# Five weighing rounds instead of six in a fused four-head attention

## The chip, the cores and the metric

The kernel runs on one core of a Trainium2 chip. The metric is the device time of one execution in microseconds (us), as the median of several runs. Engines are named as in the profile: PE is TensorE (matmuls) with its weight loads PEld, DVE is VectorE, ACT is ScalarE, POOL is GpSimd, and SP issues DMAs.

## The reference

Two layers run one after the other over 2048 rows of 128 numbers. Each layer is a layer norm, an attention, a second block (attention and a mixture of experts) as a gate, and a residual. The part that matters here is the attention inside the second layer's gate: four heads of width 32 whose keys and values are shared by the heads, over all 2048 rows, with no mask.

```python
def _L1_ffn_ref(X, g1, g2, Wq, Wkc, Wvc, Wo, Wr, expert_bias, ...):
    nx = _rmsnorm(X, g1)
    Q = (nx @ Wq.T).reshape(B, S, H, dk).transpose(0, 2, 1, 3)
    Kc = nx @ Wkc.T
    Vc = nx @ Wvc.T
    scores = jnp.einsum('bhsd,btd->bhst', Q, Kc) * scale
    attn = jax.nn.softmax(scores, axis=-1)
    out = jnp.einsum('bhst,btd->bhsd', attn, Vc)
    out = out.transpose(0, 2, 1, 3).reshape(B, S, d) @ Wo.T
    X = X + out
    ...
```

## The kernel before, in words

The rows are cut into 16 tiles of 128. The four-head attention works on one query tile `i` after the other (0 to 15). Within a tile it steps through 16 slots `t`, one for each key tile. Each engine has its own program, written out by hand, and waits for the others by semaphores; the order within an engine is fixed by the loops named `shared_tile` (one for each engine) and by constants that say at which slot a piece of work comes.

For every slot PE makes one transposed scores matmul (`scores_t`, L1858: key tile by 4 heads x 128 queries) and one maxima matmul for a coming query tile (`maximum`, L1848). The maxima matmuls alternate between two PSUM banks; DVE reduces each to one maximum for each row (`maximum`, L1005), and PE writes a bank again only when DVE has read it. When the 16 reduces of a query tile are in, which happens in slot 8, `cut_maximum` (L1012 to L1016) turns them into a rounded part (the copy in L1014) and the difference to it (L1016). PE turns those into rows in slot 11 (`turn_maxima`, L1838).

ACT takes the scores of two slots at a time, a pair, and writes their exponentials to a buffer `pm` of eight pairs (`probabilities`, L1395). PE then weighs the values with them in rounds (`weigh`, L1870): the key tiles 3r, 3r+1, 3r+2 of round r go each to 32 columns of the array and 32 partitions of PSUM bank 6, and the fourth 32 columns take a matmul with ones (L1877), which adds up a sum of the same tiles' exponentials for the softmax's denominator. The four groups of array columns work side by side. An f32 matmul shows as two records of PE, here called two passes. The rounds stand at these slots:

```python
ROUNDS = [(0, 1, 2), (3, 4, 5), (6, 7, 8), (9, 10, 11), (12, 13, 14), (15,)]
PIECES = [(0, 1), (2, 3, 4), (5, 6, 7), (8, 9, 10), (11, 12, 13), (14, 15)]
ROUND_SLOT = (8, 8, 14, 14, 19, 19)
```

Slot 19 is slot 3 of the next query tile, so the last two rounds of a tile are worked there. `PIECES` are the key tiles whose exponentials are added before the ones matmul of a round. POOL adds the first five pieces into a ring of three buffers `sp` (`whole_sum`, L693 for the first two key tiles, L698 for the third). DVE adds the sixth, key tiles 14 and 15 (`last_sum`, L1022), in slot 1 of the next query tile. In that slot DVE's order is: the reduce of slot 1, the last sum, the reduces of slots 2 and 3, the query difference (`query_tile`, L1044), the division (`shared_divided`, L1038), the reduce of slot 4. After its sixth round ACT copies bank 6 (`sums`, L1402).

Preparation for the next stage is spread over the slots by `PREP`: at slot 2 in query tiles 1 to 4, 6, 8, 10, 12 and 14, at slots 5 and 9 in others. POOL also works the inverse roots (L566 to L569). No DMA runs in this stage apart from what was issued long before. After the 16 tiles the expert stage follows (L1988 and on).

Of the kernel before, what the change touches and what calls it, by code (L numbers as in the profile page):

```python
# [6 lines left out]
P = 128  # L7
T = 2048
NT = T // P
D = 128  # L10
F32 = mybir.dt.float32
F32R = mybir.dt.float32r
# [3 lines left out]
ALU = mybir.AluOpType  # L16
# [25 lines left out]
HM = 4  # L42
DM = D // HM
# [3 lines left out]
PAIRS = NT // 2  # L47
HELD = 8
PARTS = 3
ROUNDS = [(0, 1, 2), (3, 4, 5), (6, 7, 8), (9, 10, 11), (12, 13, 14), (15,)]  # L50
PIECES = [(0, 1), (2, 3, 4), (5, 6, 7), (8, 9, 10), (11, 12, 13), (14, 15)]
NR = len(ROUNDS)
POOL_PIECES = NR - 1
SUM_RING = 3
ROUND_SLOT = (8, 8, 14, 14, 19, 19)
MU = HM * T // 512
PREP = {(1, 2): ("s1", 0), (2, 2): ("s1", 1), (3, 2): ("s1", 2), (4, 2): ("s1", 3),
# [91 lines left out]

def round_of(t):  # L150

    return [r for r, tiles in enumerate(ROUNDS) if t in tiles][0]


def piece_of(t):

    return [p for p, tiles in enumerate(PIECES) if t in tiles][0]


def rounds_at(slot):  # L160

    return [r for r in range(NR) if slot == ROUND_SLOT[r]]

# [10 lines left out]
def bass_recurrent_two_layers(nc, A, out):  # L174
# [4 lines left out]
    with ExitStack() as ctx:  # L179
        def sb(name, shape, dt=F32):  # L180
            return ctx.enter_context(nc.sbuf_tensor(name, shape, dt))

        def sem(name):
            return ctx.enter_context(nc.semaphore(name))
# [31 lines left out]
        ones = sb("ones", [P, P])  # L216
# [81 lines left out]
        qkv = region.take(NT, D + 2 * DM)  # L298
# [14 lines left out]
        pm = region.take(HELD, 2 * HM * P)  # L313
# [63 lines left out]
        sum_step = sem("sum_step"); sum_ready = sem("sum_ready"); last_sum_ready = sem("last_sum_ready"); oT_ready = sem("oT_ready"); o_turned = sem("o_turned")  # L377
# [22 lines left out]
        def bank(n):  # L400
            return ps[:, n, :]
# [44 lines left out]
        for i in range(NT + 2):  # L446
# [18 lines left out]
            if i >= NT - 1:  # L465
                first = 0 if i == NT - 1 else 8 if i == NT else 12
# [58 lines left out]
        def _(pool):  # L525
            link = Link(pool, pool_step)
# [35 lines left out]
            def inverse_root(n, g, eps):  # L562

                r = each_group[g]
                pool.wait_ge(var_ready[n], TG * (g + 1))
                link(pool.tensor_tensor(msq[:, r], mv[:, r, 0], mv[:, r, 0], ALU.mult))  # L566
                link(pool.tensor_tensor(msq[:, r], msq[:, r], mv[:, r, 1], ALU.add))
                link(pool.tensor_scalar(vare[:, r], msq[:, r], eps, None, ALU.add))
                pool.tensor_tensor(rstd[:, r], vare[:, r], mhalf[:, r], ALU.pow).then_inc(rstd_ready[n], 1)  # L569
# [114 lines left out]

            def whole_sum(i, p, first):

                tiles = PIECES[p]
                o = sp[:, p % SUM_RING, :]
                held = lambda t: pm[:, t // 2 % HELD, t % 2 * HM * P:(t % 2 + 1) * HM * P]
                if not (first and p < SUM_RING):  # L690
                    pool.wait_ge(round_done, i * NR + p - SUM_RING + 1)
                pool.wait_ge(p_whole, i * PAIRS + tiles[1] // 2 + 1)
                ins = pool.tensor_tensor(o, held(tiles[0]), held(tiles[1]), ALU.add)  # L693
                if len(tiles) == 3:
                    ins.then_inc(sum_step, 1)
                    pool.wait_ge(sum_step, i * (POOL_PIECES - 1) + p)
                    pool.wait_ge(p_whole, i * PAIRS + tiles[2] // 2 + 1)
                    ins = pool.tensor_tensor(o, o, held(tiles[2]), ALU.add)  # L698
                ins.then_inc(sum_ready, 1)
# [3 lines left out]
            def low_rows(g):  # L703
                pool.wait_ge(xh_ready, g + 1)
                pool.tensor_tensor(xl[g], xnT[:, tokens(g)], xh[g].bitcast(F32), ALU.subtract).then_inc(xl_ready, 1)

            def shared_tile(i, parity, first=False, more=True):
                for p in range(POOL_PIECES):
                    whole_sum(i, p, first)
                if i in (6, 10, 14):  # L710
                    inverse_root(4, (i - 6) // 4, 1e-6)
                if i == 7:
                    low_rows(0)

            over_tiles(shared_tile)
            pool.memset(euler[:, :, :], math.e).then_inc(euler_ready, 1)
            low_rows(1)
# [3 lines left out]
            last = each_group[NG - 1]  # L721
# [7 lines left out]
        def _(dve):  # L729
            link = Link(dve, dve_step)  # L730
# [276 lines left out]
            def cut_maximum(i, parity):  # L1007

                high, low = (qtile2[:, parity, :, R_ROWS + n] for n in range(2))
                dve.wait_ge(mx_read, i * MU + MU)  # L1010
                dve.wait_ge(tile_ready, i + 1)
                dve.tensor_reduce(negm[:, :], mxp[:, :, :], AX.X, ALU.max, negate=True).then_inc(m_step, 1)  # L1012
                dve.wait_ge(m_step, i * MSTEPS + 1)
                dve.tensor_copy(high.bitcast(F32R), negm[:, :]).then_inc(m_step, 1)  # L1014
                dve.wait_ge(m_step, i * MSTEPS + 2)
                dve.tensor_tensor(low.bitcast(F32R), negm[:, :], high, ALU.subtract).then_inc(m_step, 1)  # L1016

            def last_sum(i):

                dve.wait_ge(round_done, i * NR + NR - SUM_RING)  # L1020
                dve.wait_ge(p_whole, i * PAIRS + PAIRS)
                dve.tensor_tensor(sp[:, (NR - 1) % SUM_RING, :], pm[:, (PAIRS - 1) % HELD, 0:HM * P],  # L1022
                                  pm[:, (PAIRS - 1) % HELD, HM * P:2 * HM * P], ALU.add).then_inc(last_sum_ready, 1)

            def shared_out(i):

# [24 lines left out]
            for stage, i in chunk_order:  # L1051
                if stage in steps:
                    steps[stage](i)
            cut_maximum(0, 0)

            def residual1(g):
# [76 lines left out]

            over_tiles(shared_tile)
            last_sum(NT - 1)
            router_weights(early_rows, rexp_ready, 2)

# [54 lines left out]
        def _(act):  # L1192
# [187 lines left out]

            def probabilities(i, k, first):
                act.wait_ge(st_filled, i * PAIRS + k + 1)
                if k >= HELD:
                    last = 2 * (k - HELD) + 1
                    act.wait_ge(round_done, i * NR + round_of(last) + 1)
                    act.wait_ge(sum_ready, i * POOL_PIECES + piece_of(last) + 1)
                elif not first:
                    last = 2 * (k + PAIRS - HELD) + 1
                    act.wait_ge(round_done, (i - 1) * NR + round_of(last) + 1)
                    if piece_of(last) < POOL_PIECES:  # L1390
                        act.wait_ge(sum_ready, (i - 1) * POOL_PIECES + piece_of(last) + 1)
                    else:
                        act.wait_ge(last_sum_ready, i)
                b = 2 + 2 * (k % 2)
                act.activation(pm[:, k % HELD, :], ps[:, b:b + 2, :].rearrange("p b c -> p (b c)"), ACT.Exp, scale=SCM).then_inc(p_whole, 1)  # L1395
# [111 lines left out]
        def _(pe):  # L1507
# [98 lines left out]
            def weigh(i, b, k, o):  # L1606
                pe.wait_ge(a_drained, k + 1)
                for j in range(b, min(b + 4, i + 1)):
                    ins = pe.matmul(o[:, 0:D], probT[:, k % 2, P * (j - b):P * (j - b + 1)], v[:, j, :],  # L1609
                                    start=(j == 0), stop=(j == i))  # L1610
                if b + 4 > i:
                    ins.then_inc(d_filled, 1)
# [250 lines left out]
            def weigh(i, r, first):  # L1863

                if r == 0 and not first:
                    pe.wait_ge(oT_ready, i)
                for t in ROUNDS[r]:
                    g = t % PARTS
                    pe.wait_ge(p_whole, i * PAIRS + t // 2 + 1)
                    pe.matmul(bank(6)[DM * g:DM * (g + 1), :], qkv[:, t, D + DM:D + 2 * DM],  # L1870
                              pm[:, t // 2 % HELD, t % 2 * HM * P:(t % 2 + 1) * HM * P],
                              start=(t < PARTS), stop=(t + PARTS >= NT), skip_group_check=True)
                if r < POOL_PIECES:
                    pe.wait_ge(sum_ready, i * POOL_PIECES + r + 1)
                else:
                    pe.wait_ge(last_sum_ready, i + 1)
                pe.matmul(bank(6)[DM * PARTS:P, :], ones[:, 0:DM], sp[:, r % SUM_RING, :], start=(r == 0), stop=(r == NR - 1),  # L1877
                          skip_group_check=True).then_inc(round_done, 1)

            def turn_rows(i):  # L1880
                pe.wait_ge(oT_ready, i + 1)
# [122 lines left out]
            for j in range(NCH):  # L2004
                for e in range(ES + 1):
# [4 lines left out]
                    if j == 0 and e in LAST_PREP:  # L2010
                        stage, g = LAST_PREP[e]
# [43 lines left out]
```

## Time and profile before

| | us |
|---|---|
| median of 3 runs (726.57 to 730.09) | 727.01 |
| the profiled execution | 730.43 |
| its span, first to last instruction | 727.7 |
| PE busy (4496 matmuls) | 643.6 |
| DVE busy | 498.0 |
| ACT busy | 347.8 |
| POOL busy | 322.7 |

The mean granted clock of TensorE is 0.945 of its full speed. The span is about 2.7 us shorter than the execution that it was taken from. Busy time is added up over stages with different limits; the four-head attention runs from about 342 to 624 us of the span. A busy PE counts pipelined matmuls, whose ends are modelled.

### The profile page before, as it was taken

What the parts mean: (1) busy time and instruction counts of PE and PEld (TensorE: products, weight loads), DVE (VectorE), ACT (ScalarE), POOL (GpSimd) and SP (SyncE); (2) the same over time, 40 slices, a digit from 0 to 9 for tenths busy, and PEclk for the clock granted to TensorE, in tenths of its full rate; (3) what the DMA queues carried; (4) which work ended last, traced back from release to release, by engine and by line L of the source; (5) the groups of instructions that cost most, each with busy time, mean ns of one, the idle gap of its engine ahead of it and who ended that gap; (6) DMA issues with size and microseconds to landing.
All of it is one profiled execution on the core that took longest, in us unless ns stands there. A gap on an engine that the chain in (4) does not pass through costs nothing.

```text
span 727.7 us, 12385 instructions
## 1 busy us (share of the span) xinstructions
PE 643.6 (88%) x4496; PEld 410.0 (56%) x4497; DVE 498.0 (68%) x1134; ACT 347.8 (48%) x585; POOL 322.7 (44%) x343
## 2 busy tenths in 40 slices
PE   3877999899759998877999999999999998798996
PEld 1465789767634665443555545454545543587885
DVE  7456444449474787687677787878787872678777
ACT  0442454346652555531556665665565656332221
POOL 6344400075053316412566676777676768123000
PEclk9987999999965999996899999999999999999999
DMA  9600112210000000000000000000000000000001
GB/s 309 258 1 24 50 45 60 55 55 5 1 0 1 2 2 3 2 2 0 1 1 1 0 2 1 1 1 0 1 1 1 0 1 1 1 1 14 1 15 29
DMA packets 16598, 17.30 MB, mean 24 GB/s; under 512 B 1696, under 2 KB 15008, under 8 KB 16160
## 3 DMA queue, kind: packets, MB, share of 16 engines
q1 hardware_dynamic: 15520, 14.48, 5.9%
q0 software_dynamic: 1024, 2.10, 0.9%
q8 instruction: 34, 0.56, 0.3%
q14 instruction: 20, 0.16, 0.1%
HBM read 11.34 MB, written 5.24 MB: 23 GB/s over the span
## 4 chain that ended last, share of the span: by engine, by line
PE 65%; DVE 21%; ACT 5%; issue 4%; POOL 2%; DMA 2%; SPq 0%; DVEq 0%; POOLq 0%; ACTq 0%
PE ps L1870 10%; PE ps L1848 8%; DVE region L1005 7%; PE ps L1858 5%; PE ps L1609 5%; PE ps L1592 4%; PE ps L1999 4%; PE ps L1656 3%; PE ps L1765 2%; PE ps L1988 2%; PE ps L1781 2%; PE ps L1990 2%; PE ps L1989 2%; PE ps L1646 2%; PE ps L1601 1%
## 5 line engine op out<-in xcount | busy, mean ns | idle before, releaser
L1005 DVE TENSOR_REDUCE region<-ps 128x1 f32<-128x512 f32 x256 | 168.1, 687 | 58.8 <-PE ps L1848 57.9
L1395 ACT ACTIVATE region<-ps 128x1024 f32<-128x1024 f32 x128 | 129.6, 1021 | 93.9 <-PE ps L1858 92.5
L693 POOL TENSOR_TENSOR region<-region 128x512 f32<-128x512 f32 x80 | 105.0, 1315 | 64.0 <-ACT region L1395 56.6
L1848 PE MATMUL ps<-kr,qmr 96*128 96x512 f32 x256 | 115.0, 457 | 12.6 <-DVE region L1005 8.8
L1858 PE MATMUL ps<-qmr,kr 98*128 98x512 f32 x256 | 111.2, 442 | 3.3 <-ACT region L1395 2.6
L1877 PE MATMUL ps<-region,ones 128*32 128x512 f32 x192 | 92.6, 603 | 2.6 <-DVE region L1022 2.6
L698 POOL TENSOR_TENSOR region<-region 128x512 f32<-128x512 f32 x64 | 82.1, 1283 | 28.8 <-ACT region L1395 24.9
L1870 PE MATMUL ps<-region 128*32 128x512 f32 x512 | 92.0, 599 | 0.1
L1848 PEld LDWEIGHTS ps<-kr,qmr 96*128 96x128 f32 x256 | 50.1, 197 | 55.7 <-DVE region L1005 51.5
L1858 PEld LDWEIGHTS ps<-qmr,kr 98*128 98x128 f32 x256 | 49.2, 194 | 51.0 <-issue 40.6
L1492 ACT ACTIVATE region<-ps 128x512 f32<-128x512 f32 x36 | 21.5, 597 | 62.5 <-PE ps L1990 62.5
L1609 PE MATMUL ps<-region 128*128 128x128 f32 x272 | 39.6, 296 | 9.7 <-ACT region L1249 9.7
L623 POOL DMA_INDIRECT region<-slots_out,slot x16 | 15.2, 947 | 65.0 <-DMA slots_out<-og 60.4
L1999 PE MATMUL ps<-e,region 128*128 128x128 f32 x288 | 39.8, 283 | 4.5 <-DVE region L1143 4.5
L1609 PEld LDWEIGHTS ps<-region 128*128 128x128 f32 x272 | 35.2, 203 | 13.9 <-ACT region L1249 13.7
L1154 DVE SCALAR_TENSOR_TENSOR xn<-ps,region,xn 128x128 f32<-128x128 f32 x144 | 40.3, 344 | 3.4 <-PE ps L1999 3.3
L1999 PEld LDWEIGHTS ps<-e,region 128*128 128x128 f32 x288 | 37.1, 195 | 9.6 <-DVE region L1143 8.0
L1870 PEld LDWEIGHTS ps<-region 128*32 128x32 f32 x512 | 18.6, 109 | 42.1 <-issue 39.5
L1249 ACT ACTIVATE region<-ps 128x512 f32<-128x512 f32 (+3 forms) x40 | 20.0, 531 | 43.4 <-PE ps L1601 43.1
L1143 DVE TENSOR_TENSOR region<-region,ps 128x512 f32<-128x512 f32 x36 | 24.6, 685 | 20.5 <-ACT region L1492 20.3
L1592 PE MATMUL ps<-region 128*128 128x512 f32 (+3 forms) x80 | 35.7, 584 | 3.2 <-ACT region L1237 2.5
L649 POOL TENSOR_SCALAR region<-region,mask 128x512 f32<-128x512 f32 x12 | 18.6, 1568 | 30.6 <-ACT region L1327 30.6
(280 smaller groups left out, 1199.4 us busy)
## 6 DMA issues: line engine op xcount, KB each, us to landing
region<-in_w SPq DMA_DIRECT2D x2, 2048.0 KB, 12.5
slots_in<-zeros SPq DMA_DIRECT2D x1, 1536.0 KB, 9.0
region<-slots_in SPq DMA_DIRECT2D x6, 256.0 KB, 2.9
slots_out<-og SPq DMA_DIRECT2D x6, 256.0 KB, 2.4
e<-in_e SPq DMA_DIRECT2D x1, 1152.0 KB, 15.7
x<-in_x SPq DMA_DIRECT2D x4, 256.0 KB, 3.6
out<-y SPq DMA_DIRECT2D x4, 256.0 KB, 2.3
e<-in_e SPq DMA_DIRECT2D x1, 576.0 KB, 16.6
```

Source lines behind the costliest of these rows:

```text
L693: ins = pool.tensor_tensor(o, held(tiles[0]), held(tiles[1]), ALU.add)
L698: ins = pool.tensor_tensor(o, o, held(tiles[2]), ALU.add)
L1005: dve.tensor_reduce(mxp[:, u // HM, u % HM:u % HM + 1], bank(b), AX.X, ALU.max).then_inc(mx_read, 1)
L1154: dve.scalar_tensor_tensor(out=a_, in0=bank(4 + n_ % 2)[:, t * P:(t + 1) * P], scalar=c_, in1=a_, op0=ALU.mult, op1=ALU.add).then_inc(e_re ...
L1395: act.activation(pm[:, k % HELD, :], ps[:, b:b + 2, :].rearrange("p b c -> p (b c)"), ACT.Exp, scale=SCM).then_inc(p_whole, 1)
L1592: pe.matmul(scores_of(i)[:, c:c + m], qT[:, P * i:P * (i + 1)], kT[:, c:c + m], start=True, stop=True).then_inc(score_done, 1)
L1609: ins = pe.matmul(o[:, 0:D], probT[:, k % 2, P * (j - b):P * (j - b + 1)], v[:, j, :], start=(j == 0), stop=(j == i))
L1848: pe.matmul(bank(4 + u % 2 if first else u % 2), qm[0:R_ROWS, parity, h * P:(h + 1) * P], kr[0:R_ROWS, c:c + 512], start=True, stop=True). ...
L1858: ins = pe.matmul(bank(2 + t % 4), kr[0:M_ROWS, t * P:(t + 1) * P], qr[0:M_ROWS, parity, :], start=True, stop=True)
L1870: pe.matmul(bank(6)[DM * g:DM * (g + 1), :], qkv[:, t, D + DM:D + 2 * DM], pm[:, t // 2 % HELD, t % 2 * HM * P:(t % 2 + 1) * HM * P], star ...
L1877: pe.matmul(bank(6)[DM * PARTS:P, :], ones[:, 0:DM], sp[:, r % SUM_RING, :], start=(r == 0), stop=(r == NR - 1), skip_group_check=True).th ...
L1999: ins = pe.matmul(bank(4 + n_ % 2)[:, t * P:(t + 1) * P], h1T[:, n_ % 2, t * P:(t + 1) * P], e2[:, e, :], start=True, stop=True)
```

## The change

Key tile 15 has no round of its own any more. Its exponentials are cut in three by columns (176, 168 and 168 of 512); each cut goes to one of the three value groups as an extra matmul at the end of round 4. The ones matmul of round 4 covers key tiles 11 to 15: POOL's fifth piece (11, 12, 13), to which DVE now adds key tile 14 and then key tile 15 in two dependent additions on the same buffer. The ring of sums runs on over the tiles, with five places a tile. The maxima are rounded by a maximum of the number with itself instead of a copy.

```diff
-ROUNDS = [(0, 1, 2), (3, 4, 5), (6, 7, 8), (9, 10, 11), (12, 13, 14), (15,)]
-PIECES = [(0, 1), (2, 3, 4), (5, 6, 7), (8, 9, 10), (11, 12, 13), (14, 15)]
+ROUNDS = [(0, 1, 2), (3, 4, 5), (6, 7, 8), (9, 10, 11), (12, 13, 14)]
+PIECES = [(0, 1), (2, 3, 4), (5, 6, 7), (8, 9, 10), (11, 12, 13)]
 NR = len(ROUNDS)
-POOL_PIECES = NR - 1
+LONE = NT - 1
+LONE_CUTS = [(0, 176), (176, 344), (344, 512)]
 SUM_RING = 3
-ROUND_SLOT = (8, 8, 14, 14, 19, 19)
+ROUND_SLOT = (8, 8, 14, 14, 19)
...
             def whole_sum(i, p, first):
-                tiles = PIECES[p]
-                o = sp[:, p % SUM_RING, :]
+                tiles, n = PIECES[p], i * NR + p
+                o = sp[:, n % SUM_RING, :]
...
-                if not (first and p < SUM_RING):
-                    pool.wait_ge(round_done, i * NR + p - SUM_RING + 1)
+                if n >= SUM_RING:
+                    pool.wait_ge(round_done, n - SUM_RING + 1)
...
-                dve.tensor_copy(high.bitcast(F32R), negm[:, :]).then_inc(m_step, 1)
+                dve.tensor_tensor(high.bitcast(F32R), negm[:, :], negm[:, :], ALU.max).then_inc(m_step, 1)
...
             def last_sum(i):
-                dve.wait_ge(round_done, i * NR + NR - SUM_RING)
+                n = i * NR + NR - 1
+                dve.wait_ge(sum_ready, n + 1)
                 dve.wait_ge(p_whole, i * PAIRS + PAIRS)
-                dve.tensor_tensor(sp[:, (NR - 1) % SUM_RING, :], pm[:, (PAIRS - 1) % HELD, 0:HM * P],
-                                  pm[:, (PAIRS - 1) % HELD, HM * P:2 * HM * P], ALU.add).then_inc(last_sum_ready, 1)
+                o = sp[:, n % SUM_RING, :]
+                link(dve.tensor_tensor(o, o, pm[:, LONE // 2, 0:HM * P], ALU.add))
+                dve.tensor_tensor(o, o, pm[:, LONE // 2, HM * P:2 * HM * P], ALU.add).then_inc(last_sum_ready, 1)
...
-                              start=(t < PARTS), stop=(t + PARTS >= NT), skip_group_check=True)
-                if r < POOL_PIECES:
-                    pe.wait_ge(sum_ready, i * POOL_PIECES + r + 1)
-                else:
+                              start=(r == 0), stop=False, skip_group_check=True)
+                pe.wait_ge(sum_ready, i * NR + r + 1)
+                if r == NR - 1:
+                    pe.wait_ge(p_whole, i * PAIRS + PAIRS)
                     pe.wait_ge(last_sum_ready, i + 1)
-                pe.matmul(bank(6)[DM * PARTS:P, :], ones[:, 0:DM], sp[:, r % SUM_RING, :], start=(r == 0), stop=(r == NR - 1),
-                          skip_group_check=True).then_inc(round_done, 1)
+                ins = pe.matmul(bank(6)[DM * PARTS:P, :], ones[:, 0:DM], sp[:, (i * NR + r) % SUM_RING, :], start=(r == 0),
+                                stop=(r == NR - 1), skip_group_check=True)
+                if r == NR - 1:
+
+                    for g, (a, b) in enumerate(LONE_CUTS):
+                        ins = pe.matmul(bank(6)[DM * g:DM * (g + 1), a:b], qkv[:, LONE, D + DM:D + 2 * DM],
+                                        pm[:, LONE // 2, HM * P + a:HM * P + b], start=False, stop=True, skip_group_check=True)
+                ins.then_inc(round_done, 1)
```

The waits of ACT's `probabilities` are rewritten for five rounds; pair 7 still waits for the last sum of the tile before. `link` marks an instruction and makes DVE wait for its end before the next one.

## Rows read from the trace of the kernel before

**Rows 1.** The page, busy time of PE over the span.

```profile
PE 643.6 (88%) x4496; PEld 410.0 (56%) x4497; DVE 498.0 (68%) x1134; ACT 347.8 (48%) x585; POOL 322.7 (44%) x343
```

**Rows 2.** Windows, tile 3: length, busy time and instructions by engine, clock, DMA.

```profile
395.00:413.00 18.00, 17.69 (x99) 9.18 (x100) 13.89 (x26) 11.12 (x17) 11.72 (x9) 1.00 0.00 1
```

**Rows 3.** Chain that ended last, tile 3: start, length, what.

```profile
398.31 0.41 PE ps L1870
...
399.87 0.70 DVE region L1005
```

**Rows 4.** Timeline, tile 3 (two POOL rows apart): start, length, engine, line.

```profile
395.97 0.68 DVE L1022 TENSOR_TENSOR region<-region 128x512 f32<-128x512 f32 x1
396.31 1.48 POOL L693 TENSOR_TENSOR region<-region 128x512 f32<-128x512 f32 x1 [2.45 <-ACT region L1395]
397.27 0.62 PE L1877 MATMUL ps<-region,ones 128*32 128x512 f32 x1
397.72 0.59 PE L1877 MATMUL ps<-region,ones 128*32 128x512 f32 x1
...
397.96 0.28 DVE L1044 TENSOR_TENSOR region<-region 128x128 fp32r<-128x128 f32 x1
...
398.58 0.59 PE L1877 MATMUL ps<-region,ones 128*32 128x512 f32 x1
399.10 0.50 PE L1858 MATMUL ps<-qmr,kr 98*128 98x512 f32 x1
...
588.86 1.83 POOL L693 TENSOR_TENSOR region<-region 128x512 f32<-128x512 f32 x1 [2.09 <-ACT region L1395]
...
L693 POOL TENSOR_TENSOR region<-region x80: 1264/1276/1835, 339.8 to 617.3; 128x512 f32<-128x512 f32 x80
```

The last of these is the line's own row: shortest, median and longest in ns.

**Rows 5.** Timeline, tile 5, POOL and DVE; the last row is of tile 13.

```profile
431.11 2.70 POOL L693 TENSOR_TENSOR region<-region 128x512 f32<-128x512 f32 x2 [2.45 <-ACT region L1395]
...
432.56 1.41 DVE L1044 TENSOR_TENSOR region<-region 128x128 fp32r<-128x128 f32 x1
...
434.09 1.96 DVE L1005 TENSOR_REDUCE region<-ps 128x1 f32<-128x512 f32 x3
...
573.50 1.40 DVE L1044 TENSOR_TENSOR region<-region 128x128 fp32r<-128x128 f32 x1
```

**Rows 6.** Timeline, the maxima's rounding in tiles 3 and 14, DVE and POOL.

```profile
403.59 0.95 DVE L1014 CAST region<-region 128x4 fp32r<-128x4 f32 x1
404.57 0.17 DVE L1016 TENSOR_TENSOR region<-region 128x4 fp32r<-128x4 f32 x1
405.05 1.98 DVE L1005 TENSOR_REDUCE region<-ps 128x1 f32<-128x512 f32 x3 [0.31 <-PE ps L1848]
...
596.77 1.29 POOL L698 TENSOR_TENSOR region<-region 128x512 f32<-128x512 f32 x1
596.96 1.12 DVE L1016 TENSOR_TENSOR region<-region 128x4 fp32r<-128x4 f32 x1
```

**Rows 7.** Chain that ended last, tile 5.

```profile
430.76 0.68 DVE region L1022
431.45 1.20 DVE region L1005 x2
432.65 1.32 DVE region L1044
433.97 0.20 DVE region L1038
```

**Rows 8.** Timeline of tile 15 and of the stage's end; the last row is the chain's.

```profile
604.75 0.72 DVE L1022 TENSOR_TENSOR region<-region 128x512 f32<-128x512 f32 x1 [2.78 <-ACT region L1395]
605.64 1.04 POOL L569 TENSOR_TENSOR rstd<-vare,mhalf 128x4 f32<-128x4 f32 x1
...
623.00 0.68 DVE L1022 TENSOR_TENSOR region<-region 128x512 f32<-128x512 f32 x1
...
623.73 1.90 PE ps L1877 x2
```

More of the change, by code:

```diff
@@ L150, in round_of @@
 def round_of(t):
-    return [r for r, tiles in enumerate(ROUNDS) if t in tiles][0]
+    return min(t // PARTS, NR - 1)
 def piece_of(t):
@@ L695, in whole_sum @@
                     ins.then_inc(sum_step, 1)
-                    pool.wait_ge(sum_step, i * (POOL_PIECES - 1) + p)
+                    pool.wait_ge(sum_step, i * (NR - 1) + p)
                     pool.wait_ge(p_whole, i * PAIRS + tiles[2] // 2 + 1)
@@ L707, in shared_tile @@
             def shared_tile(i, parity, first=False, more=True):
-                for p in range(POOL_PIECES):
+                for p in range(NR):
                     whole_sum(i, p, first)
@@ L1382, in probabilities @@
                 act.wait_ge(st_filled, i * PAIRS + k + 1)
[L1383 to L1388, printed above, removed]
+                if not first:
+                    last = 2 * k + 1
                     act.wait_ge(round_done, (i - 1) * NR + round_of(last) + 1)
-                    if piece_of(last) < POOL_PIECES:
-                        act.wait_ge(sum_ready, (i - 1) * POOL_PIECES + piece_of(last) + 1)
+                    if last < LONE:
+                        act.wait_ge(sum_ready, (i - 1) * NR + piece_of(last) + 1)
                     else:
@@ L1870, in weigh @@
                     pe.matmul(bank(6)[DM * g:DM * (g + 1), :], qkv[:, t, D + DM:D + 2 * DM],
-                              pm[:, t // 2 % HELD, t % 2 * HM * P:(t % 2 + 1) * HM * P],
-                              start=(t < PARTS), stop=(t + PARTS >= NT), skip_group_check=True)
-                if r < POOL_PIECES:
-                    pe.wait_ge(sum_ready, i * POOL_PIECES + r + 1)
-                else:
-                    pe.wait_ge(last_sum_ready, i + 1)
-                pe.matmul(bank(6)[DM * PARTS:P, :], ones[:, 0:DM], sp[:, r % SUM_RING, :], start=(r == 0), stop=(r == NR - 1),
-                          skip_group_check=True).then_inc(round_done, 1)
+                              pm[:, t // 2, t % 2 * HM * P:(t % 2 + 1) * HM * P],
+                              start=(r == 0), stop=False, skip_group_check=True)
+                pe.wait_ge(sum_ready, i * NR + r + 1)
+                if r == NR - 1:
+                    pe.wait_ge(p_whole, i * PAIRS + PAIRS)
+                    pe.wait_ge(last_sum_ready, i + 1)
+                ins = pe.matmul(bank(6)[DM * PARTS:P, :], ones[:, 0:DM], sp[:, (i * NR + r) % SUM_RING, :], start=(r == 0),
[5 more added lines that the diff above has]
+                ins.then_inc(round_done, 1)
             def turn_rows(i):
```

## The prediction, made before the changed kernel was run

> **What bounds the kernel now.** The page gives the scale: PE is busy for 643.6 us, 88% of the span [rows 1]. PE is also busy for 17.69 of 18.00 us in tile 3's stretch, at a clock of 1.00, the 2.4 GHz level [rows 2]. A busy PE need not be a full PE, so the chain of waits comes next. In tile 3 it runs through both passes of the sixth round (0.41 us for the first), the next scores matmul, and a VectorE reduce of 0.70 for which PE then stands still [rows 3]. So two engines hand the chain to and fro: PE in rounds, DVE between them, where two maxima banks let PE run only two reduces ahead. Anything added to either engine ahead of a hand-over counts.
>
> The timeline of tile 3 shows the place of the change [rows 4]. DVE's last sum starts at 395.97. POOL's first addition of the tile starts 0.34 later and lasts 1.48, where such an addition has a median of 1.276: POOL stood still for 0.20, until about 396.51, 0.14 before DVE's record ends. So a DVE addition with both inputs in SBUF and a POOL addition exclude each other. The other order shows too: DVE's query difference lasts 0.28 in tile 3 [rows 4] but 1.41 in tile 5, where it starts at 432.56 and ends 0.16 after POOL's second addition (431.11 + 2.70 = 433.81) [rows 5]; in tile 14 a 128x4 difference that begins 0.19 after a POOL addition lasts 1.12 instead of 0.17 [rows 6].
>
> Two kinds of tile matter. In nine (1 to 4, 6, 8, 10, 12, 14) PE has preparation in slot 2 and POOL's first addition stands alone, as in tile 3 (tile 14, the last of them, holds the longest such addition, 1.83) [rows 4]. In five (5, 7, 9, 11, 13) there is none, POOL runs two additions without a break, the query difference is held up each time (first at 432.56, last at 573.50) [rows 5], and the chain goes through DVE: last sum 0.68, two reduces 1.20, the held-up query difference 1.32, the division 0.20 [rows 7].
>
> **The change part by part.**
> *PE, what goes.* The sixth round's two passes are on the chain [rows 3], and each starts 0.43 after the one before [rows 4]: 0.86 a tile. Three cuts of at most 176 columns come in, one to a group of 32 array columns. A pass over 512 columns takes 0.43 [rows 4], so by proportion a cut's pass takes 0.15 and two take 0.30; the bounds are 0 and 0.43 a pass. They run beside the ones matmul of round 4, which is in the fourth group. Had the sum been ready, PE would gain 0.86 - 0.30 = 0.56 a tile, 8.4 us over fifteen tiles.
>
> *DVE, what comes.* The last sum becomes two dependent additions. The second is one more of 0.68 [rows 4]. When the first has ended at 396.65, POOL, which had been standing still, has had the port since 396.51; its record ends at 396.31 + 1.48 = 397.79. By the query difference a held-up DVE instruction works from 0.12 before POOL's end (433.81 - (433.97 - 0.28)), so the second addition ends at 397.79 - 0.12 + 0.68 = 398.35. Bounds: it waits for nothing and ends at 397.36, or it also waits for a next POOL addition (rivals).
>
> The Trainium skill's page "SBUF — State Buffer" (section "A bandwidth-pool intuition that's wrong") reports a start about 115 ns after the holder's end, for a POOL transfer behind a DVE copy. As an estimate by it, 14 tiles would each lose 0.24 more, and the sum below would be 11.1 us instead of 7.8. Here the query difference begins before POOL's record ends [rows 5], and the sum goes by that.
>
> *The new wait on PE.* Round 4's ones matmul now waits for both additions; behind it in PE's queue are the cuts, the next scores and all maxima. After a last sum PE starts 0.05 later (623.68 to 623.73) [rows 8], here at 398.40. Its second pass starts 0.45 later (397.27 to 397.72) and the next scores 0.52 after that (398.58 to 399.10) [rows 4]: 399.37, where it was 399.10. The gain of 0.56 has become a loss of 0.27. DVE isn't later still: it has two reduces (1.20) and two short operations (0.20 each) after 398.35, to 399.95, and the reduce that it does next comes from PE 0.77 after the scores (399.10 to 399.87) [rows 3, 4], at 400.14. Nine tiles: 2.4 us.
>
> *The five tiles on DVE's path.* The last sum starts at 430.76. POOL's first addition ends near 431.11 + 1.48 = 432.59, the second DVE addition at 433.15. The reduces take it to 434.35. The query difference, held up before, now finds POOL's second addition just over (it waits for the port until about 433.02 and lasts 1.27, to 434.29), so it and the division cost 0.20 each: 434.75. PE's way is later: ones at 433.20, scores at 434.17, the next reduce at 434.94, where it began at 434.09 [rows 5, 7]. That is 0.85 each, 4.3 for five. The 1.1 that the difference no longer waits is spent in here.
>
> *Tile 15 and the end.* In tile 15 the last sum at 604.75 is followed by POOL's inverse root at 605.64, which feeds ScalarE [rows 8]. A second addition from about 605.5 to 606.2 holds it until about 606.05: 0.4 (bounds 0 and 0.68). The very last sum stands on the chain with PE waiting behind it [rows 8]; POOL is done, so it costs 0.68, say 0.7. The cuts there hide beside the ones matmul.
>
> *Maxima without a copy.* The rounding lasts 0.95 at 403.59, the difference of the same shape behind it 0.17 [rows 6]: I take it that the copy waits for a POOL addition. The replacement has two SBUF inputs, like the difference behind it, which lasted 1.12 in tile 14, where it was the one that met a POOL addition. So the pair ends with POOL's addition either way: 0. DVE's next reduce waits 0.31 for PE after it [rows 6], so even a pair 0.78 shorter gains nothing. The upper bound is a rival.
>
> *The rest, at nothing.* With five rounds the ring of three sums lets POOL's second addition of a tile go without round 4 of the tile before; ScalarE's exponentials set its start in any case, and POOL has 6.3 us idle in the 18.00 of a tile [rows 2]. Were that cover gone, 0.6 a tile could come back. The exponentials' waits stay on rounds long done. No DMA moves and no SP queue is passed. Two more weight loads a tile (six for the cuts, four go) lie under passes.
>
> **The sum.** 2.4 + 4.3 + 0.4 + 0.7 = 7.8 us. The profiled execution took 730.43 (2.7 around the span) and would take 738.2. It stands 3.4 above the median of 727.01, which becomes 734.8, 1.1% slower.
>
> **The rivals.**
> 1. *Faster: the second addition is not kept waiting, nor the query difference after it.* It decides if POOL's first addition asks later than 0.71 after the first DVE addition's start, or if the port isn't given up between the two. The sum is then ready at 397.36 and the cuts end the round: nine tiles gain 0.56 each, the five 0.15 (there PE's reduce comes at 433.93), tile 15 nothing, the end loses 0.7. That is -5.1: 721.9. Against it: POOL asks 0.34 after in both kinds of tile. If only the port changes hands otherwise, DVE reaches the query difference during POOL's two additions and is held there: 0.22 in the nine, 0.65 in the five, +6.3 with the ends, still slower. Chance 0.11.
> 2. *Slower still in the five tiles.* Two POOL additions without a break may both go first. The second DVE addition then ends at 433.81 + 0.56 = 434.37 and the reduce starts at 436.16, 2.07 late: 5 x 2.07 + 2.4 + 1.1 = 13.9, 740.9. No row shows an instruction waiting across such a pair from the start. For: POOL's two records touch. Chance 0.13.
> 3. *The maxima pair is caught twice.* The copy's end and the difference's start stand 0.03 apart, and POOL's next addition is as close. If the difference loses, it takes 0.95 more, less the 0.31 of slack: 0.64 x 13 = 8.3 more, 743.1. Against: the new form is no longer than the old. Chance 0.06.
> 4. *POOL lets go earlier than its record says*, by 0.3 more. The nine tiles are then even, the five lose 0.55: 3.9 in all, 730.9. The query difference speaks against it. Chance 0.12, half of it on either side of 0.5%.
>
> **How the numbers follow.** The forecast keeps 0.58, 0.04 of it below 730.6. About 0.5% (3.6 us) is what a measurement here can tell from no change. Slower: 0.54 + 0.13 + 0.06 + 0.06 = 0.79. Same: 0.04 + 0.06 = 0.10. Faster: 0.11. The range leaves out rivals 1 and 3 (0.17) and reaches from below rival 4 to above rival 2, with the held-up addition's bounds: 727 to 742.
>
> **What would show it.** Right: two last sums a tile on DVE, the second near 1.7 us long in the fourteen tiles that have it beside POOL; PE idle or "DVE L1022" ahead of the ones matmul about 1.1 us after round 4's start; the next scores 0.3 (nine tiles) and 1.0 (five) later; the rounding still near 0.95; query differences all 0.3 or so. Wrong: second additions of 0.68 with the next scores 0.5 earlier in the nine tiles, which is rival 1; second additions near 3 us in the five, rival 2; differences of 1.1 behind the rounding, rival 3. A sum that is late while the tile's period stays is what I would have read wrongly about the hand-over.

## The result and the profile after

The changed kernel takes 736.38 us, median of 26 runs (729.80 to 739.52), against 729.27 for the kernel before on the same chips (26 runs, 720.69 to 732.72): a ratio of 1.0111, 95% interval 1.0086 to 1.0136. It is slower by 1.1%. A ratio here leaves out executions more than 1.5% above the fastest of their kernel, so it is not the quotient of the medians; in run 12 below that leaves six executions of twelve, and the median of all twelve, 728.27, is 0.1% under the 729.22 of before.

The profiled execution of after has a span of 728.3 us, hardly more than the 727.7 of before. Two rows of each timeline show why the spans can't be set against each other. They are DVE's negated maximum of query tiles 0 and 14, first before, then after:

```profile
351.49 0.17 DVE L1012 TENSOR_REDUCE region<-region 128x4 f32<-128x16 f32 x1
...
596.55 0.17 DVE L1012 TENSOR_REDUCE region<-region 128x4 f32<-128x16 f32 x1
```

```profile
343.49 0.17 DVE L1013 TENSOR_REDUCE region<-region 128x4 f32<-128x16 f32 x1
...
596.29 0.17 DVE L1013 TENSOR_REDUCE region<-region 128x4 f32<-128x16 f32 x1
```

The after execution came to tile 0 8.0 us sooner, and hardly anything that the change touches lies ahead of that; runs 9 and 10 below, whose work up to there is the same as that of after, came there at 352.11 and 353.88, so this is the spread of the earlier stages (mean granted clock up to there 0.92 in after, 0.90 in before). From tile 0 to tile 14 it then took 252.80 us, where before took 245.06: 7.74 more, at a granted clock of 1.00 in both. Everything below is measured by this stretch, and by the ratio where there is one. A tile's period is the time from one such row to the next, and the stretch holds fourteen of them.

The page of after, busy time over the span and the costliest group of the ones matmul [rows 1]:

```profile
PE 637.1 (87%) x4528; PEld 406.2 (56%) x4529; DVE 516.3 (71%) x1150; ACT 347.6 (48%) x585; POOL 325.6 (45%) x343
...
L1876 PE MATMUL ps<-region,ones 128*32 128x512 f32 x160 | 77.6, 598 | 9.8 <-DVE region L1026 9.8
```

PE does less (6.5 us) in a longer stretch. Ahead of the ones matmul it is idle for 9.8 us in all (3.47 of it at the stage's end), and what ends that time is L1026, the second addition of the last sum. DVE's busy time is 18.3 longer, though sixteen additions of 0.68 are 10.9: the rest is waiting inside the records, less what the query difference no longer waits.

The timeline of after in tile 3, DVE, POOL and PE (start, length, engine, line) [rows 4]:

```profile
388.58 0.68 DVE L1025 TENSOR_TENSOR region<-region 128x512 f32<-128x512 f32 x1
388.92 1.48 POOL L694 TENSOR_TENSOR region<-region 128x512 f32<-128x512 f32 x1 [2.45 <-ACT region L1394]
...
389.30 1.65 DVE L1026 TENSOR_TENSOR region<-region 128x512 f32<-128x512 f32 x1
...
391.10 0.59 PE L1876 MATMUL ps<-region,ones 128*32 128x512 f32 x1 [0.20 <-DVE region L1026]
```

The chain of waits of the same stretch [rows 3]:

```profile
389.30 1.66 DVE region L1026
390.96 0.14 issue
391.10 0.34 PE ps L1876
391.44 0.15 PE ps L1881 x3
391.59 0.53 PE ps L1876
392.12 0.43 PE ps L1857
...
392.82 0.70 DVE region L1006
```

The two additions have the same shape and inputs of the same kind, but one lasts 0.68 and the other 1.65. POOL's addition, which asked 0.34 after the first one began, has the port until near 390.40, and the second ends 0.55 after POOL's record. Only then does PE start the ones matmul, 0.14 later. PE's idle row (0.20) is not the whole loss: the values' passes of round 4 ran alone, where the ones matmul should have been beside them. The cuts' passes put 0.15 on the chain between its two passes.

In tile 5, which has no preparation in slot 2 [rows 5, 7]:

```profile
424.43 3.14 POOL L694 TENSOR_TENSOR region<-region 128x512 f32<-128x512 f32 x2 [2.44 <-ACT region L1394]
...
424.80 1.65 DVE L1026 TENSOR_TENSOR region<-region 128x512 f32<-128x512 f32 x1
...
426.60 0.59 PE L1876 MATMUL ps<-region,ones 128*32 128x512 f32 x1 [0.89 <-DVE region L1026]
...
427.57 0.28 DVE L1047 TENSOR_TENSOR region<-region 128x128 fp32r<-128x128 f32 x1
427.77 0.28 DVE L1041 TENSOR_TENSOR region<-region 128x128 f32<-128x128 f32 x1
428.32 1.97 DVE L1006 TENSOR_REDUCE region<-ps 128x1 f32<-128x512 f32 x3 [0.27 <-PE ps L1847]
```

POOL's two records together last 3.14 where before they lasted 2.70: DVE's waiting addition worked between them (the first of the two ends at 425.90, DVE's addition at 426.45). The query difference, 1.41 before, is 0.28, and the next reduce waits for PE (0.27), not for DVE.

The rounding of the maxima in tile 3 and its pair in tile 14, DVE [rows 6]:

```profile
396.54 0.95 DVE L1015 TENSOR_TENSOR region<-region 128x4 fp32r<-128x4 f32 x1
397.52 0.17 DVE L1017 TENSOR_TENSOR region<-region 128x4 fp32r<-128x4 f32 x1
398.01 1.98 DVE L1006 TENSOR_REDUCE region<-ps 128x1 f32<-128x512 f32 x3 [0.32 <-PE ps L1847]
...
596.69 1.14 DVE L1017 TENSOR_TENSOR region<-region 128x4 fp32r<-128x4 f32 x1
```

The rounding lasts 0.95 as before, with 0.32 of waiting for PE behind it, where before had 0.31.

Tile 15 and the stage's end, DVE, POOL and PE [rows 8]:

```profile
604.48 0.72 DVE L1025 TENSOR_TENSOR region<-region 128x512 f32<-128x512 f32 x1 [2.78 <-ACT region L1394]
605.37 1.45 POOL L570 TENSOR_TENSOR rstd<-vare,mhalf 128x4 f32<-128x4 f32 x1
...
623.16 0.68 DVE L1025 TENSOR_TENSOR region<-region 128x512 f32<-128x512 f32 x1
623.88 0.69 DVE L1026 TENSOR_TENSOR region<-region 128x512 f32<-128x512 f32 x1
...
624.72 0.59 PE L1876 MATMUL ps<-region,ones 128*32 128x512 f32 x1 [3.47 <-DVE region L1026]
...
625.88 0.80 PE L1993 MATMUL ps<-first_rows,ehl 128*128 128x512 f32 x1
```

POOL's inverse root ends 2.34 after the start of tile 15's first addition (before: 1.93), and at the end PE starts 1.56 after the start of the last sum (before: 0.73). The last row is the first matmul of the expert stage. Before had it here:

```profile
625.57 0.80 PE L1988 MATMUL ps<-first_rows,ehl 128*128 128x512 f32 x1
```

It comes 2.72 after the start of the last sum where it came 2.57, so of the 0.83 by which PE's release is later only 0.15 reaches the expert stage in these two executions. In before the granted clock fell to 0.50, the 1.2 GHz level, under the two passes of the sixth round, which are 0.84 apart; in after the first passes are 0.42 apart at 1.00, and the clock fell behind them. Where it is 1.00 in both forms, in runs 8 and 5 below, the two distances are 1.71 and 2.50: 0.8.

### The profile page after: what moved, and what is told of

Its sections match the earlier page's. It is cut to its first block, busy times and chain, and to the rows that moved or that the text cites. A ratio compares the mean times of both kernels' runs of the same rounds, so it can differ in the third digit from the quotient of the medians.

```text
span 728.3 us, 12481 instructions
## 1 busy us (share of the span) xinstructions
PE 637.1 (87%) x4528; PEld 406.2 (56%) x4529; DVE 516.3 (71%) x1150; ACT 347.6 (48%) x585; POOL 325.6 (45%) x343
## 4 chain that ended last, share of the span: by engine, by line
PE 62%; DVE 25%; ACT 5%; issue 5%; DMA 2%; POOL 1%; SPq 0%; DVEq 0%; ACTq 0%; POOLq 0%
PE ps L1869 8%; PE ps L1847 7%; DVE region L1006 7%; PE ps L1857 5%; PE ps L1608 4%; PE ps L1591 3%; PE ps L2004 3%; DVE region L1026 3%; PE ps L1655 3%; PE ps L1764 2%; PE ps L1876 2%; PE ps L1993 2%; PE ps L1780 2%; PE ps L1995 2%; PE ps L1994 2%
## 5 line engine op out<-in xcount | busy, mean ns | idle before, releaser
L694 POOL TENSOR_TENSOR region<-region 128x512 f32<-128x512 f32 x80 | 107.1, 1341 | 61.9 <-ACT region L1394 60.1
L1847 PE MATMUL ps<-kr,qmr 96*128 96x512 f32 x256 | 116.6, 466 | 11.2 <-DVE region L1006 7.3
L699 POOL TENSOR_TENSOR region<-region 128x512 f32<-128x512 f32 x64 | 82.1, 1282 | 36.5 <-ACT region L1394 32.6
L1876 PE MATMUL ps<-region,ones 128*32 128x512 f32 x160 | 77.6, 598 | 9.8 <-DVE region L1026 9.8
L1869 PE MATMUL ps<-region 128*32 128x512 f32 x480 | 79.3, 600 | 0.1
L1591 PE MATMUL ps<-region 128*128 128x512 f32 (+3 forms) x80 | 33.5, 552 | 3.2 <-ACT region L1240 2.5
L1869 PEld LDWEIGHTS ps<-region 128*32 128x32 f32 x480 | 15.3, 109 | 32.7 <-issue 30.8
```

What stands on the lines that cost most here:

```text
L1591: pe.matmul(scores_of(i)[:, c:c + m], qT[:, P * i:P * (i + 1)], kT[:, c:c + m], start=True, stop=True).then_inc(score_done, 1)
L1847: pe.matmul(bank(4 + u % 2 if first else u % 2), qm[0:R_ROWS, parity, h * P:(h + 1) * P], kr[0:R_ROWS, c:c + 512], start=True, stop=True). ...
L1876: ins = pe.matmul(bank(6)[DM * PARTS:P, :], ones[:, 0:DM], sp[:, (i * NR + r) % SUM_RING, :], start=(r == 0), stop=(r == NR - 1), skip_gro ...
```

## The experiments

The theory to be tested: the change is slower because the second addition meets POOL's first addition, and PE waits for it; the order of PE's work in five rounds is by itself faster. The rivals were that the new rounding, the one more DVE operation as such, or the place of POOL's work alone explain the time. The table has all figures; "stretch" is tile 0 to tile 14 as above, at a granted clock of 1.00 in every run. Runs 6, 7 and 10 were executed once and have no ratio.

| run | built on | stretch, us | ratio to before (95%) |
|---|---|---|---|
| before | | 245.06 | |
| after | | 252.80 | 1.0111 (1.0086 to 1.0136) |
| 1 copy back | after | 252.96 | 1.0112 (1.0057 to 1.0166) |
| 2 POOL behind the sum | after | 250.64 | 1.0112 (1.0072 to 1.0152) |
| 3 idle addition | before | 248.75 | 1.0062 (1.0030 to 1.0094) |
| 4 one addition | after | 240.20 | 0.9916 (0.9882 to 0.9950) |
| 5 POOL behind the division | after | 243.20 | 0.9998 (0.9971 to 1.0025) |
| 6 one cut | after | 253.33 | |
| 7 one cut | run 5 | 246.48 | |
| 8 POOL behind the division | before | 244.29 | 1.0003 (0.9979 to 1.0027) |
| 9 POOL's additions apart | after | 239.67 | 0.9935 (0.9913 to 0.9957) |
| 10 one wait | after | 252.35 | |
| 11 runs 9 and 10 together | after | 239.28 | 0.9886 (0.9864 to 0.9909) |
| 12 one cut | run 11 | 244.50 | 0.9944 (0.9905 to 0.9982) |

**Run 1, the rounding as a copy again.**

```diff
-                dve.tensor_tensor(high.bitcast(F32R), negm[:, :], negm[:, :], ALU.max).then_inc(m_step, 1)
+                dve.tensor_copy(high.bitcast(F32R), negm[:, :]).then_inc(m_step, 1)
```

> The changed kernel with the copy put back for the rounding of the maxima. Theory (the second addition is held by POOL's first addition and PE waits for it): the rounding plays no part, so the stretch from tile 0's negated maximum to tile 14's stays at 252.8 us (within 0.3), the rounding lasts about 0.95 as it does with the maximum, and the time is the changed kernel's, about 1.1% above before. Rival (the new rounding costs): the stretch falls by 0.2 or more a tile, 3 us and more.

The stretch changes by 0.16 us: the rounding has no part in the result, in either form.

**Run 2, POOL's first addition behind the tile before's last sum.**

```diff
+                if p == 0 and i > 0:
+                    pool.wait_ge(last_sum_ready, i)
```

> The changed kernel, but POOL's first addition of a tile waits until DVE's last sum of the tile before is done, so that the port is free for the second addition. Theory: the second addition lasts 0.68 instead of 1.65, the nine tiles with work in slot 2 gain about 0.55 against before (period 16.85 instead of 17.4 in tiles 2 to 4), the five others about 0.15, the stretch falls from before's 245.1 to about 239.5, and the whole is 0.5 to 0.7% faster than before. Rival 1 (the second addition's own 0.68 on DVE is what is lost, whoever has the port): the stretch stays within 2 us of the changed kernel's 252.8. Rival 2 (POOL, started later, becomes the bound): second additions of 0.68 but a stretch above 245.

The time stayed and the hold moved. The timeline of run 2 in tile 3, DVE and POOL; the last row is the division in tile 14:

```profile
391.86 0.69 DVE L1028 TENSOR_TENSOR region<-region 128x512 f32<-128x512 f32 x1
...
392.68 2.56 POOL L696 TENSOR_TENSOR region<-region 128x512 f32<-128x512 f32 x2 [3.65 <-DVE region L1028]
...
394.03 1.36 DVE L1043 TENSOR_TENSOR region<-region 128x128 f32<-128x128 f32 x1
...
592.79 0.45 DVE L1043 TENSOR_TENSOR region<-region 128x128 f32<-128x128 f32 x1
```

The second addition is 0.69 now, as the theory said. But POOL's two additions, later and without a break, catch the division (1.36 instead of 0.28), which also has both inputs in SBUF. I had overlooked it: the theory counted the operations that were held before, not those that could be. DVE then comes late to its next reduce, and that takes back most of what PE gained. The tiles bear it out: tile 1, which has no division, and tile 14, where it is hardly caught, are 0.66 and 0.91 shorter than in after; the other twelve differ by less than 0.1 each. The stretch of 239.5 that the theory gave was missed. It lies above 245, as the second rival had it, but not for that rival's reason: what the chain of tile 3 goes through is the held-up division (1.29), not POOL's sums.

**Run 3, one more addition on DVE in the kernel before,** over constants into a buffer that nobody reads; no one waits for it.

```diff
+                dve.wait_ge(last_sum_ready, i + 1)
+                link.mark(dve.tensor_tensor(spare[:, :], *(e13[:, e:e + 2, :].rearrange("p e d -> p (e d)") for e in (0, 2)), ALU.add))
```

> The kernel before (six rounds) with one more DVE addition of the same shape behind the last sum, over constants and into a buffer that nobody reads; PE is released by the first addition as before. It computes something beside the reference's work and leaves nothing out. Theory: the added one is held too (about 1.65), the nine tiles lose under 0.15 each because PE's round covers DVE, the five lose about 0.65 each: the stretch grows by 3 to 4.5 us, about half of the change's 7.7. Rival 1 (DVE's time alone): the stretch grows by the change's full 7.7 or more. Rival (only PE's wait counts): it grows by under 1.

This addition is held as long (1.66) and costs 3.7 us: about 0.1 in each of the nine tiles and 0.5 to 0.6 in the five. So of the 7.74 about half comes even where PE needn't wait for it, 2.8 of the 3.7 in the five tiles where DVE was on the path [rows 7].

**Run 4, the changed kernel without its second addition.** The exponentials of key tile 15 are left out of the denominators.

```diff
-                link(dve.tensor_tensor(o, o, pm[:, LONE // 2, 0:HM * P], ALU.add))
-                dve.tensor_tensor(o, o, pm[:, LONE // 2, HM * P:2 * HM * P], ALU.add).then_inc(last_sum_ready, 1)
+                dve.tensor_tensor(o, o, pm[:, LONE // 2, 0:HM * P], ALU.add).then_inc(last_sum_ready, 1)
```

> The changed kernel without DVE's second addition: key tile 15 is left out of the softmax's denominators. Theory: the sum is ready when PE needs it, so the nine tiles gain 0.55 each against before, the five, where the query difference is held up by POOL again (1.4), gain nothing (0.1 at most): the stretch comes to 239 to 241, 0.6 to 0.8% faster than before. Rival 2 (the cuts cost more on PE than by their columns): the stretch stays at 244 or above though the sum is early.

The stretch falls to 240.20, 4.9 under the kernel before. Five rounds with the three cuts are worth that much, and the second addition where it stands costs 12.6, or 0.90 a tile. The gain is all in the nine tiles; the five are as long as before, as was expected, but POOL holds the division there in four of them (1.38 to 1.39) and the query difference in tile 9 alone (1.43).

**Run 5, both POOL additions behind the division.**

```diff
+                if p == 0 and i == 1:
+                    pool.wait_ge(last_sum_ready, 1)
+                if p == 0 and i > 1:
+                    pool.wait_ge(om_ready, i - 1)
```

> The changed kernel, but POOL's first addition of a tile waits until DVE's division in slot 3 is done (in tile 1, which has none, until the last sum is). Theory, mended after the run in which POOL waited for the last sum alone: what POOL holds up is whichever two-input DVE operation meets it, the second addition, the query difference or the division; with all three out of its way the nine tiles come to a period about 0.57 below before's (16.8 in tiles 2 to 4), the five to about 0.15 below (16.7), the stretch to 238.5 to 240, and the whole to 0.5 to 0.8% faster than before. Rival 1 (DVE's own extra 0.68 is the loss): the stretch stays above 247. Rival 2 (POOL started 1.6 us later is late for rounds 0 and 1): PE waits for POOL's sums in slot 8, and the stretch stays above 244.

No DVE operation of slots 1 to 3 is held now (0.69, 0.28, 0.28), and the stretch is 9.6 shorter than after. It is 243.20, not below 240, since POOL has become late. Its timeline and PE's in run 5:

```profile
396.86 2.52 POOL L698 TENSOR_TENSOR region<-region 128x512 f32<-128x512 f32 x2 [5.23 <-DVE region L1045]
399.46 1.28 POOL L703 TENSOR_TENSOR region<-region 128x512 f32<-128x512 f32 x1
...
400.50 0.61 PE L1873 MATMUL ps<-region 128*32 128x512 f32 x3
400.79 0.62 PE L1880 MATMUL ps<-region,ones 128*32 128x512 f32 x1
```

Round 1's sum ends at 400.74 and its ones matmul starts 0.29 after the value passes that it should run beside. The theory held for DVE. POOL being late, the second rival's cause, takes 0.3 to 0.4 in ten of the fourteen tiles (against run 9 below, where it is in time), though the stretch stays under the 244 that this rival named. The rounding in slot 8 is held longer too (1.22 where it was 0.95, in tile 3), but DVE's next reduce still waits for PE behind it.

**Runs 6 and 7, one cut of 512 columns instead of three,** in the changed kernel and in run 5.

```diff
-LONE_CUTS = [(0, 176), (176, 344), (344, 512)]
+LONE_CUTS = [(0, 512)]
```

> The changed kernel with key tile 15 in one piece of 512 columns in the first value group instead of three cuts. Theory: since the ones matmul of round 4 waits for the sum and ends last, the spreading gains nothing as the kernel stands: the stretch stays at 252.8 within 1 us. Rival (the cuts are what the round costs): it grows by 0.5 a tile, 7 us and more.

> The kernel in which POOL waits for the division, with key tile 15 in one piece of 512 columns. Theory: with the sum in time the cuts end the round, so one piece costs what the sixth round cost: the nine tiles lose 0.5 to 0.6 each against the same kernel with three cuts, the stretch comes to 244 to 245.5. Rival: the stretch stays within 1 us of that kernel's.

In the changed kernel the three cuts save 0.5 us of the stretch, next to nothing. In run 5, where the sum is in time, they save 3.3, more than I had expected: one cut makes the nine tiles 4.2 longer together, and tiles 5, 9 and 13 0.3 shorter each. The spreading is worth something only when PE's passes, not the sum, end the round.

**Run 8, run 5's edit in the kernel before.**

> The kernel before (six rounds) with the same wait of POOL for DVE's division. Theory: PE's two rounds cover DVE in the nine tiles, so nothing is gained there; in the five the query difference is no longer held, and PE then sets the pace, 0.15 each: the stretch falls from 245.1 to 244.0 to 244.6, the time is unchanged within 0.3%. Rival (POOL's place alone is worth the gain, with or without the change): the stretch falls to 241 or less.

The stretch is 0.8 us shorter, and the ratio shows no difference: POOL's place alone is not what makes run 5 faster than after.

**Run 9, POOL's two additions apart:** the first beside DVE's two PSUM reduces, the second behind the division.

```diff
+                if p == 0 and i > 0:
+                    pool.wait_ge(last_sum_ready, i)
+                if p == 1 and i > 1:
+                    pool.wait_ge(om_ready, i - 1)
```

> The changed kernel with POOL's first addition of a tile waiting for the tile before's second DVE addition and its second one for the division (om): the first then runs beside DVE's two PSUM reduces, which did not hold it in any run so far, and the second follows the division. Theory (the five-round order is worth its 0.56 a tile as long as no DVE operation with two SBUF inputs meets a POOL addition and POOL's own additions come in time): second addition 0.69 long, query difference 0.28, division 0.2, no wait of PE on POOL ahead of round 1's ones; periods of tiles 2 to 4 near 16.85 us (17.4 in the kernel before), stretch of fourteen tiles 239.3 us (238.5 to 240.5; kernel before 245.1, both additions behind the division 243.2), so the whole 0.6% to 0.8% below the kernel before. Rival (POOL is late again whatever the order, because the two additions apart end no earlier than both behind the division): stretch above 242, whole within 0.3% of the kernel before.

The stretch and the ratio came as expected: 239.67, 5.4 under the kernel before, and 0.9935. Against what was expected, the query difference meets POOL's end a little (0.45 instead of 0.28, in tile 3), which costs nothing there, as DVE still waits 0.13 for PE behind the division. This place of POOL was not tried in the kernel before; but run 4, with POOL where it was, has 4.9 of the 5.4.

**Run 10, the ones matmul of round 4 waiting for the second addition alone.**

```diff
-                pe.wait_ge(sum_ready, i * NR + r + 1)
                 if r == NR - 1:
-                    pe.wait_ge(p_whole, i * PAIRS + PAIRS)
                     pe.wait_ge(last_sum_ready, i + 1)
+                else:
+                    pe.wait_ge(sum_ready, i * NR + r + 1)
```

> The changed kernel with the ones matmul of round 4 waiting for the second addition's semaphore alone; the two other waits there, which it implies, are gone. Theory (PE's 0.14 between the second addition's end and its start is the price of three waits one after the other): the gap falls to 0.05, stretch of fourteen tiles 251.4 us (0.1 less in each). Rival (the gap belongs to the hand-over itself): gap 0.14 again and a stretch of 252.5 to 253.1.

The chain of run 10 in tile 3:

```profile
382.27 1.67 DVE region L1026
383.94 0.04 issue
383.98 0.34 PE ps L1876
```

The gap is 0.04 instead of 0.14, so it is the price of the two waits that had long been met. The stretch gives back 0.45 and not 1.4: the periods of tiles 2 to 14 are 0.06 shorter each, and tile 1's is 0.33 longer in this execution. So the gap is shown, and its worth is nearer 0.06 a tile; in tile 3 the way from the ones matmul to the next scores is 0.03 longer (1.05 for 1.02).

**Run 11, runs 9 and 10 together.**

> The two edits before together. Theory: with the sum in time PE has slack ahead of round 4's ones, so the single wait adds nothing to what POOL's place gives: stretch 239.3 us, within 0.3 of the run with POOL's place alone. Rival (the three waits cost PE 0.1 a tile even when all are met): stretch 1.0 to 1.4 us shorter than that run.

The timeline of run 11 in tile 3, DVE, PE and POOL:

```profile
376.25 0.68 DVE L1029 TENSOR_TENSOR region<-region 128x512 f32<-128x512 f32 x1
...
376.97 0.69 DVE L1030 TENSOR_TENSOR region<-region 128x512 f32<-128x512 f32 x1
...
377.72 0.62 PE L1880 MATMUL ps<-region,ones 128*32 128x512 f32 x1
377.80 1.28 POOL L698 TENSOR_TENSOR region<-region 128x512 f32<-128x512 f32 x1 [3.65 <-DVE region L1030]
...
378.42 0.46 PE L1885 MATMUL ps<-region 128*32 128x176 f32 x6
```

The additions follow each other unheld, PE starts the ones matmul 0.06 after the second, and POOL begins behind it. The stretch is 239.28, 0.39 under run 9, a little more than the 0.3 that the theory allowed: the single wait adds nothing in the nine tiles, as it had it, and 0.06 in each of the five, and the rival's 1.0 to 1.4 did not come. The median is 722.39, 1.1% under the kernel before. The stretch accounts for 0.8% (5.8 of 729); the rest of the distance to run 9 lies outside the stretch, and no run tells whether it is more than the spread of the other stages. This version is faster than both kernels.

**Run 12, run 11 with one cut** (the edit of run 6).

> The run with POOL's two additions placed apart and the single wait, with key tile 15 weighed in one pair of passes over all 512 columns in one group of the array instead of three cuts of 168 to 176 columns over three groups. With both additions behind the division this cost 0.24 a tile. Theory (with the sum in time, PE's passes end the round, so what a cut is longer than the ones matmul beside it comes onto the chain): 0.25 to 0.56 a tile in the nine tiles (two passes of 0.43 take the place of two of 0.15), 0.2 to 0.3 in the five, stretch 243.0 to 245.5 us against 239.3, whole 0.5% to 0.9% slower than the run with three cuts. Rival (the passes lie beside those of the ones matmul whatever their width): stretch 239.0 to 239.8, whole the same.

The stretch is 244.50, 5.2 longer, and nearly all that five rounds had gained in it is gone. The chain of run 12 in tile 3:

```profile
380.81 0.17 PE ps L1880
380.98 0.67 PE ps L1885 x2
381.66 0.43 PE ps L1861
```

The wide passes put 0.67 on the chain. The nine tiles lose 0.58 each, just above the 0.56 that I gave as the most. The five lose nothing, which misses the 0.2 to 0.3 that I gave them.

## Why the prediction came out

It said 734.8 us, 7.8 more than the median it started from (1.1%), and the ratio says 1.1%. By its steps:

- **The second addition is held by POOL's first: right.** It lasts 1.65 or 1.66 in all fourteen tiles and ends 0.55 after POOL's record (predicted: 0.68 less 0.12, 0.56). Run 4 removes it, and the loss turns into a gain.
- **PE is released 0.05 later: mis-sized.** That term of the sum measured 0.14 to 0.15 (tile 3 and the end). I took it from a matmul with one wait [rows 8], and the new one has three; run 10 has one again, and 0.04. By the periods the nine tiles lose 0.35 instead of 0.27 and the five 0.92 instead of 0.85: 3.1 + 4.6 = 7.7, where 6.7 was forecast. Of the 0.08 a tile that is more, run 10 gives back 0.06. Two smaller errors behind the release cancel in tile 3, by luck: the next scores come 1.02 after the ones matmul where 0.97 was added up, and the reduce 0.70 after them where 0.77 was.
- **The five tiles: right in kind.** The addition takes the port between POOL's two, the query difference no longer waits, and PE comes later than DVE. Rival 2, both POOL additions first, would have shown a second addition near 3 us.
- **Tile 15 and the end: right in kind, the end hidden in part.** The inverse root comes 0.41 later (0.4 forecast), and the last sum starts 26.87 after tile 14's row where it started 26.45 after it. At the end PE comes 0.83 later (0.7 forecast), again by the 0.1 of the three waits. Only 0.15 of it reached the expert stage in these two executions, by the granted clock, which the prediction did not consider there; how often that happens is not shown.
- **The rounding at nothing: right,** by the row and by run 1. Its difference was never caught a second time, so rival 3 did not come.
- **Rivals 1 and 4** did not come either. Run 11 makes the condition of rival 1 true by other means, and its working for the stretch (0.56 a tile for nine tiles, 0.15 for five: 5.8) fits 5.78 measured, in part by luck: the nine gain 0.59 each and the five 0.10.
- **The sum.** 7.7 + 0.4 + 0.8 is 8.9 by the rows of PE's release. From tile 0's row to the expert stage the two profiled executions differ by 8.3 (282.39 and 274.08), and the ratio's interval allows 6.3 to 9.9. That 7.8 comes as near as this to 8.1, the ratio's middle, is luck in part: the stretch was forecast 1.0 short, and the end came out 0.55 less than forecast in these two executions.

## What to carry to other kernels

An operation moved to another engine's queue is priced by what holds it there, not by its length alone: 0.68 of DVE work cost 0.90 a tile, since POOL asked for the port while the first of two dependent additions ran. Where two engines exclude each other, list every operation of the one that could meet the other's, not only those that are held now, before anything is moved; run 2 shows the hold going to the next one in line. And a reordering that saves work on PE is worth nothing until what it waits for is in time: the three cuts gave 0.5 us in the changed kernel and 5.2 once the sum was there.

## What the runs showed of the hardware

- A DVE addition that waits for the port gets it between two POOL additions that follow each other without a break: the pair's records last 3.14 instead of 2.70 in tile 5.
- A held addition works from 0.13 before the end of POOL's record, if the last 0.68 of its own record are its work (388.92 + 1.48 = 390.40; 389.30 + 1.65 - 0.68 = 390.27), in tile 3. The Trainium skill, page "SBUF — State Buffer", section "A bandwidth-pool intuition that's wrong (but worth ruling out)", has a start some 115 ns after the holder's end, for a POOL transfer behind a DVE copy. As an estimate by it, the second addition of tile 3 would have ended near 391.20; it ended at 390.95, so the measurement decides for the earlier start.
- Apart from the copy (below), what was held had both inputs in SBUF: the additions, the query difference, the division in run 2 (1.36). Two PSUM reduces beside POOL's first addition in run 2 lasted what they always do (1.28). The same page of the Trainium skill, section "Who interferes with whom", says that a VectorE instruction with two SBUF inputs contends with a GpSimd instruction that reads SBUF, and that tensor_reduce never does on trn2; the trace agrees with both.
- Two waits that had long been met cost PE 0.09 ahead of a matmul (0.146 between DVE's record and PE's in all sixteen tiles of after, 0.054 in run 10). Why they do isn't shown.
- The copy that rounded the maxima and the maximum of two SBUF inputs that took its place are held alike, 0.95 each.
- PE stood still for 2.61 us ahead of the last round in before and for 3.47 in after. The granted clock fell to 0.50 under the first pass in before and only behind the first passes in after, so the longer wait did not bring the earlier fall.
